# Splitting the row maxima without a negated copy, summing the two attention kinds by a reduction, one logarithm per pair of heads, and a new order of the tower's work

**Trace summary.** One profiled execution on the slowest core, in us unless ns is written; L12 is line 12 of the kernel. 1 busy time (PEld: TensorE's weight loads), 2 busy tenths in 40 slices (PEclk: granted clock), 3 DMA queues, 4 the chain that ended last, 5 costly groups with the idle time before them and its releaser, 6 DMA issues. The chain is left out here.

```text
span 4901.1 us, 101268 instructions
## 1 busy us (share of the span) xinstructions
PE 4476.3 (91%) x33408; PEld 3411.3 (70%) x33408; DVE 3386.5 (69%) x6503; ACT 2951.4 (60%) x4762; POOL 3005.0 (61%) x2508
## 2 busy tenths in 40 slices
PE   4999999989999998998998999864999999999998
PEld 3666666656666666665666666534999999999997
DVE  3787788878787887887887788752555555555554
ACT  1788888878887887887887788861222222222221
POOL 1566667767766776776776676754555555555553
PEclk9999999999999999999999999976999999999999
DMA  3332323322323232332323232302233233232222
GB/s 94 63 77 56 78 64 69 74 59 54 79 56 73 57 79 54 71 62 54 79 57 75 54 76 56 74 17 78 45 63 62 44 62 62 45 62 44 46 46 33
DMA packets 185692, 300.84 MB, mean 61 GB/s; under 512 B 38180, under 2 KB 158246, under 8 KB 171942
## 3 DMA queue, kind: packets, MB, share of 16 engines
q1 hardware_dynamic: 127910, 228.02, 21.1%
q0 software_dynamic: 57344, 67.41, 8.8%
HBM read 170.80 MB, written 123.21 MB: 60 GB/s over the span
## 5 line engine op out<-in xcount | busy, mean ns | idle before, releaser
L1638 ACT ACTIVATE h_f<-h_ps 128x512 f32<-128x512 f32 x512 | 305.4, 599 | 998.7 <-PE h_ps L1606 981.1
L1290 POOL TENSOR_TENSOR zb<-z_sb,b 128x512 f32<-128x512 f32 x512 | 545.9, 1066 | 540.2 <-DVE z_sb L1037 528.1
L1012 DVE TENSOR_REDUCE rmax<-b_ps 128x2 f32<-128x512 f32 x1024 | 700.5, 684 | 253.9 <-PE b_ps L613 247.8
L1540 POOL DMA_INDIRECT out<-eo,out_id x256 | 430.8, 1683 | 514.0 <-DMA out<-eo,out_id 324.0
L1294 POOL TENSOR_TENSOR u_sb<-zb,z_sb 128x512 f32<-128x512 f32 x512 | 651.5, 1272 | 117.6 <-POOL zb L1290 96.6
L1037 DVE TENSOR_SCALAR z_sb<-raw_ps 128x1024 int32<-128x1024 int32 x512 | 621.7, 1214 | 29.8 <-PE raw_ps L639 29.8
L861 ACT ACTIVATE p_sb<-sh_ps 128x1024 f32<-128x1024 f32 x512 | 521.3, 1018 | 160.6 <-PE sh_ps L639 151.4
L1618 PE MATMUL o_ps<-w_hi,ht_hi 128*128 128x256 f32 x2048 | 581.4, 284 | 0.0
L1618 PE MATMUL o_ps<-w_lo,ht_hi 128*128 128x256 f32 x2048 | 576.7, 282 | 0.0
L1618 PE MATMUL o_ps<-w_hi,ht_lo 128*128 128x256 f32 x2048 | 576.0, 281 | 0.0
L881 ACT ACTIVATE g_sb<-u_sb 128x1024 f32<-128x1024 f32 x512 | 541.2, 1057 | 16.2
(11 more groups left out here) (172 smaller groups left out, 10250.0 us busy)
## 6 DMA issues: line engine op xcount, KB each, us to landing
qk_dram<-qkp SPq DMA_DIRECT2D x384, 128.0 KB
q_stack<-qk_dram SPq DMA_DIRECT2D x384, 128.0 KB
k_stack<-qk_dram SPq DMA_DIRECT2D x64, 384.0 KB
xb<-in_x SPq DMA_DIRECT2D x64, 256.0 KB, 3.6
k_stack<-qk_dram SPq DMA_DIRECT2D x64, 256.0 KB
x_dram<-x SPq DMA_DIRECT2D x64, 256.0 KB, 2.6
out<-h SPq DMA_DIRECT2D x64, 256.0 KB, 4.1
w_raw<-in_w_experts SPq DMA_DIRECT2D x8, 2048.0 KB, 8.4
```

What stands on the lines that cost most here:

```text
L1012: dve.tensor_reduce(rmax[:, slot(h), :], b_ps[:, :].rearrange("p (l m) -> p l m", l=2), AX, ALU.max)\
L1290: pool.tensor_tensor(zb[:, :], z_sb[b][:, 1, :], b8[:, h:h + 1].broadcast_to((P, 512)), ALU.add)\
L1540: pool.indirect_dma_start(out=out, out_offset=bass.IndirectOffsetOnAxis(ap=out_id[q.b][:, j:j + 1], axis=0), in_=eo[q.b][:, j, :], in_offs ...
```

**Timings so far.**

| what | value |
|---|---|
| profiled execution | 4902.86 us |
| its span | 4901.1 us, mean granted TensorE clock 0.957 |
| 1000 to 2000 us (tower), busy of 1000 us | PE 914.88, DVE 791.83, ACT 802.71, POOL 681.04, granted clock 0.95 |
| 3400 to 4901 us (experts), busy of 1501 us | PE 1478.58 |
| a batch in the tower | 20 of the transposes of maxima in 1000 us |
| `g_sb<-u_sb`, ScalarE, 128x1024 | 1057 ns each |

**Task.**

```python
S = jnp.einsum('bhnd,bhmd->bhnm', Q, K) / dh ** 0.5
W_tau = jax.nn.softmax(S, axis=-1)
b_ = beta.reshape(1, H, 1, 1)
t_ = t.reshape(1, H, 1, 1)
W_sigma = 1.0 / ((1.0 + jnp.abs(S) / b_) ** 2 + t_ ** 2)
W_sigma = W_sigma / W_sigma.sum(axis=-1, keepdims=True)
tau = jnp.einsum('bhnm,bhmd->bhnd', W_tau, V)...
sigma = jnp.einsum('bhnm,bhmd->bhnd', W_sigma, V)...
f = 0.5 * tau + 0.5 * sigma
y = f @ Wo.T + bo
```

**Modification.** The maxima are multiplied by -1 into the first bf16 part directly; the remainder is formed from the maxima by one instruction with two operations; the second part is written by a reduction over an axis of length one, where a conversion stood. The two kinds of attention are added by a reduction over the axis of kinds, where an addition of two operands stood. The polynomial is rewritten as 1 + (slope z + offset)^2, so that both heads of a pair have the same constant and one logarithm covers both; GpSimd's first instruction becomes a multiply and add with a scalar for each partition. The orders of all engines in the tower are rewritten.

```diff
-                    dve.tensor_scalar(nmx[:, :, :], rmax[:, :, :], -1.0, None, ALU.mult).then_inc(s["nm_neg"], 1)
-                    need(dve, s["nm_neg"], n.before(1, 1))
-                    need(dve, s["mt_full"], n.before(1))
-                    dve.tensor_copy(part(0), nmx[:, :, :]).then_inc(s["nm_h"], 1)
+                    need(dve, s["mt_full"], n.before(1))
+                    dve.tensor_scalar(part(0), rmax[:, :, :], -1.0, None, ALU.mult).then_inc(s["nm_h"], 1)
                     need(dve, s["nm_h"], n.before(1, 1))
-                    dve.tensor_tensor(nmr[:, :, :], nmx[:, :, :], part(0), ALU.subtract).then_inc(s["nm_r"], 1)
+                    dve.scalar_tensor_tensor(out=nmr[:, :, :], in0=rmax[:, :, :], scalar=-1.0, in1=part(0),
+                                             op0=ALU.mult, op1=ALU.subtract).then_inc(s["nm_r"], 1)
                     need(dve, s["nm_r"], n.before(1, 1))
-                    dve.tensor_copy(part(1), nmr[:, :, :]).then_inc(s["nm_m"], 1)
+                    dve.tensor_reduce(part(1), nmr[:, :, :].rearrange("p h (l a) -> p h l a", a=1), AX, ALU.max).then_inc(s["nm_m"], 1)
...
-                    dve.tensor_tensor(f_n[:, :, t * 64:t * 64 + 64], nv[:, :, 0, :], nv[:, :, 1, :], ALU.add)\
+                    dve.tensor_reduce(f_n[:, :, t * 64:t * 64 + 64], ntv[:, :, :, :, :].rearrange("p l k h d -> p l (h d) k"), AX, ALU.add)\
...
-                    act.activation(u_sb[b][:, 0, :], z_sb[b][:, 0, :], ACT.Square, bias=b4[:, h:h + 1])\
+                    act.activation(u_sb[b][:, 0, :], z_sb[b][:, 0, :], ACT.Square, scale=slope[:, h:h + 1], bias=offset[:, h:h + 1])\
...
-                    act.activation(u_sb[b][:, 1, :], u_sb[b][:, 1, :], ACT.Ln, bias=c16[:, h + 1:h + 2])\
-                    act.activation(u_sb[b][:, 0, :], u_sb[b][:, 0, :], ACT.Ln, bias=c16t[:, h:h + 1])\
+                    act.activation(u_sb[b][:, :, :].rearrange("p j n -> p (j n)"), u_sb[b][:, :, :].rearrange("p j n -> p (j n)"),
+                                   ACT.Ln, bias=one[:, 0:1]).then_inc(s["l_ready"], 1)
...
-                    pool.tensor_tensor(zb[:, :], z_sb[b][:, 1, :], b8[:, h:h + 1].broadcast_to((P, 512)), ALU.add)\
+                    pool.tensor_scalar(zb[:, :], z_sb[b][:, 1, :], slope[:, h:h + 1], offset[:, h:h + 1], ALU.mult, ALU.add)\
...
-                    pool.tensor_tensor(u_sb[b][:, 1, :], zb[:, :], z_sb[b][:, 1, :], ALU.mult).then_inc(s["u_pool"], 1)
+                    pool.tensor_tensor(u_sb[b][:, 1, :], zb[:, :], zb[:, :], ALU.mult).then_inc(s["u_pool"], 1)
```

More of the change, by code:

```diff
@@ L242, in tower @@
         t_sb = sb("t_sb", [P, nh])
-        b8 = sb("b8", [P, nh])
+        slope = sb("slope", [P, nh])
         b4 = sb("b4", [P, nh])
-        c16t = sb("c16t", [P, nh])
-        c16 = sb("c16", [P, nh])
+        offset = sb("offset", [P, nh])
+        one = sb("one", [P, 1])
         eps = sb("eps", [P, 1])
@@ L388, in _ @@
             def _(dve):
-                fills = [(zero_f, 0.0), (ones_b[:, :], 1.0), (eps[:, :], EPS), (filled[:, :, :], 0.0)]
+                fills = [(zero_f, 0.0), (ones_b[:, :], 1.0), (eps[:, :], EPS), (one[:, :], 1.0), (filled[:, :, :], 0.0)]
                 fills += [(v[:, :, :, :], 0.0) for v in v_sb]
@@ L405, in _ @@
                 dve.tensor_tensor(ew_t[:, :, :], ew_t[:, :, :], mask_sb[:, :, :], ALU.mult).then_inc(s_d, 1)
-                dve.tensor_scalar(b8[:, :], beta_sb[:, :], 8.0, None, ALU.mult).then_inc(s_d, 1)
                 dve.tensor_scalar(b4[:, :], beta_sb[:, :], 4.0, None, ALU.mult).then_inc(s_d, 1)
+                dve.tensor_scalar(t_sb[:, :].bitcast(I32), t_sb[:, :].bitcast(I32), 0x7FFFFFFF, None, ALU.bitwise_and).then_inc(s_d, 1)
                 dve.wait_ge(s_d, 11)
-                dve.tensor_tensor(c16t[:, :], b4[:, :], t_sb[:, :], ALU.mult).then_inc(s_d, 1)
-                dve.tensor_tensor(c16[:, :], b4[:, :], b4[:, :], ALU.mult).then_inc(s_d, 1)
+                dve.tensor_scalar(t_sb[:, :], t_sb[:, :], 1e-6, None, ALU.max).then_inc(s_d, 1)
+                dve.wait_ge(s_d, 12)
+                dve.tensor_tensor(slope[:, :], b4[:, :], t_sb[:, :], ALU.mult).then_inc(s_d, 1)
+                dve.reciprocal(offset[:, :], t_sb[:, :]).then_inc(s_d, 1)
                 dve.wait_ge(s_d, 13)
-                dve.tensor_tensor(c16t[:, :], c16t[:, :], c16t[:, :], ALU.mult).then_inc(s_d, 1)
-                dve.wait_ge(s_d, 14)
-                dve.tensor_tensor(c16[:, :], c16[:, :], c16t[:, :], ALU.add).then_inc(s_d, 1)
+                dve.reciprocal(slope[:, :], slope[:, :]).then_inc(s_d, 1)
             @block.scalar
@@ L425, in tower @@
             x1t_full x1t_ready qk_full qk_copied part_h part_r part_m part_l v_full v_ready
-            mx_full mx_ready nm_neg nm_h nm_r nm_m nm_r2 mparts_ready mt_full mt_ready
+            mx_full mx_ready nm_h nm_r nm_m nm_r2 mparts_ready mt_full mt_ready
             raw_full z_ready sq_ready zb_ready u_pool l_ready g_ready sh_full p_ready
@@ L497, in step @@
                         load_maxrow(i + 1)
+                    if has(i + -1, nb):
+                        store_x2(i + -1)
+                    if has(i + -1, nb):
+                        store_h2(i + -1)
                     if has(i + 3, nb):
                         store_qk(i + 3)
-                    if has(i + -1, nb):
-                        store_h2(i + -1)
                 load_x(Batch(0))
@@ L732, in on @@
                             what(i + d, *args)
-                    on(C, -1, shifted_scores, 3)
                     on(B, 2, den, 0)
-                    on(M, 0, max_scores, 8)
+                    on(M, 0, max_scores, 10)
                     on(B, 2, den, 1)
-                    on(C, -1, raw_scores, 6)
-                    on(C, -1, shifted_scores, 4)
+                    on(C, -1, raw_scores, 7)
+                    on(M, 0, max_scores, 11)
+                    on(C, -1, shifted_scores, 5)
                     on(C, -1, weighted, 1, 0)
-                    on(M, 0, max_scores, 9)
                     on(C, -1, weighted, 1, 1)
                     on(B, 2, num, 0)
-                    on(C, -1, shifted_scores, 5)
-                    on(M, 0, max_scores, 10)
+                    on(C, -1, shifted_scores, 6)
+                    on(M, 0, max_scores, 12)
+                    on(C, -1, weighted_transposed, 1)
+                    on(M, 0, raw_scores, 0)
                     on(B, 2, num, 1)
-                    on(C, -1, raw_scores, 7)
-                    on(C, -1, weighted_transposed, 1)
-                    on(B, 2, mix_out, 0)
[L750 to L761, removed]
+                    on(M, 0, max_scores, 13)
+                    on(C, -1, shifted_scores, 7)
+                    on(C, -1, weighted, 2, 0)
+                    on(C, -1, weighted, 2, 1)
+                    on(M, 0, max_scores, 14)
+                    on(B, 2, mix_out, 0)
                     on(M, 0, max_scores, 15)
@@ L764, in step @@
                     on(M, 0, raw_scores, 1)
+                    on(B, 2, mix_out, 1)
                     on(M, 0, keep_busy)
                     on(M, 0, max_transposed)
+                    on(M, 0, raw_scores, 2)
+                    on(C, -1, weighted, 3, 0)
+                    on(C, -1, weighted, 3, 1)
+                    on(X, 1, project_v)
+                    on(M, 0, raw_scores, 3)
+                    on(D, -2, x2_transposed)
+                    on(X, 1, max_scores, 0)
+                    on(M, 0, shifted_scores, 0)
@@ L767, in step @@
+                    on(A, 3, kv, 0)
+                    on(X, 1, max_scores, 1)
+                    on(M, 0, shifted_scores, 1)
+                    on(M, 0, raw_scores, 4)
+                    on(C, -1, weighted_transposed, 3)
+                    on(X, 1, max_scores, 2)
                     on(D, -2, logits)
-                    on(X, 1, project_v)
+                    on(M, 0, shifted_scores, 2)
+                    on(X, 1, max_scores, 3)
+                    on(B, 2, x1_transposed)
+                    on(X, 1, max_scores, 4)
@@ L769, in step @@
                     if counted:
                         positions(counted, i + -2 if D else None)
[L771 to L774, removed]
+                    on(M, 0, shifted_scores, 3)
                     on(B, 2, project, 0, counted)
-                    on(M, 0, raw_scores, 2)
-                    on(X, 1, max_scores, 0)
-                    on(C, -1, weighted_transposed, 3)
@@ L779, in step @@
-                    on(M, 0, shifted_scores, 1)
+                    on(X, 1, max_scores, 5)
+                    on(A, 3, kv, 1)
+                    on(X, 1, max_scores, 6)
+                    on(M, 0, raw_scores, 5)
+                    on(M, 0, weighted, 0, 0)
                     on(B, 2, project, 1)
-                    on(X, 1, max_scores, 1)
-                    on(M, 0, raw_scores, 3)
-                    on(A, 3, kv, 1)
+                    on(M, 0, raw_scores, 6)
+                    on(X, 1, max_scores, 7)
```

(139 more changed lines are left out.)

39 lines of the change are left out of this document (3 added, 36 removed).

**After the run.** The edit cost 1.1% of the run time.

The changed kernel took 4943.15 us (median of four runs, 4933.06 to 4962.2), the kernel before beside it 4893.51 us: ratio 1.0107, 95% interval 1.0082 to 1.0132. It is slower by about 50 us, where 120 us less were forecast.

What follows compares the result with a forecast made beforehand. TensorE's own work was taken to set the tower's pace, leaving its idle time, about 4 us per 50 us batch, to win. About 1.9 us less waiting over 64 batches, 120 us, led to 4,775 us, range 4,680 to 4,890.

Steps and rivals of the forecast that it cites:

- The 2.4 us go down by about 1.9.: In the tower, TensorE's 2.4 us wait per batch for the split maxima shrinks by about 1.9 us.
- the two conversions' successors: In the split of the maxima on VectorE: negation writing the high part, 360 ns; one-element reduction replacing the second conversion, 240 ns.
- Over 64 batches 120 us.: In the tower, the shorter wait for the split maxima, about 1.9 us per batch, saves 120 us over 64 batches.
- I count nothing: Off the path: additions free 1.1 us of VectorE per batch, logarithms about 0.4 us per pair on ScalarE; no gain counted.
- TensorE waits 3.5 us more per batch for a score bank or for the max row.: In the tower, the new order adds this wait, eats the gain and gives about 5,000 us; slower at 0.16.

**Why the prediction was wrong.**

**The main cause.** The new wait is for the max row, a DMA of 24 KB in three pieces that puts the negated maxima into the query stack. It lands behind 1.5 MB of stack loads, which are let go by the last shifted scores of the batch before. Counted from those scores, as a mean of the batches between 1000 and 3000 us, the row landed after 16.6 us in the kernel before and TensorE came to need it after 18.0, so it was there in time. In the changed kernel both moved: TensorE came 2.0 us earlier, after 16.0, and the row landed 1.9 us later, after 18.5. TensorE now stands still for the difference, 2.8 us per batch between 1000 and 2000 us, in one piece. Then its granted clock often fell: 0.50 in the 10 us behind a wait of 4.34 us, 0.91 in the stretch from 1000 to 2000 us against 0.95 before. With about half of the stack bytes left out (the queries of fifteen of the sixteen heads), and nothing else changed, the row landed after 15.7 us, the wait fell to 0.6 us per batch and the kernel took 4693.77 us in place of 4943.15. With twelve filler matmuls in the wait, which bring nothing forward but keep the clock at 0.99, it took 4802.07 us. So of the 249 us that half of the stack bytes give back, an estimated 141 are the low clock, if both runs act on the same loss.

**Why the row lands later.** The last stack load landed after 13.6 us before and 15.0 in the changed kernel, and the row some 0.5 us later behind it. This comes with the new orders: with the old ones and the changed instructions the row landed after 16.5 us, with the new orders alone after 17.5. The new order of the DMA queue makes the stack loads wait for the stores of the split queries and keys (48.3 us in 20 batches, before 1.3) and puts two stores of 256 KB behind the row; that one of these is the reason was not tested by itself.

**"The 2.4 us go down by about 1.9."** This is TensorE's wait per batch for VectorE, which splits the negated row maxima into three bf16 parts. Right for order and instructions together: the chain of the split maxima went from some 3 us to 1.0, and TensorE no longer waits for it at all. The estimates for the two conversions' successors were 360 and 240 ns, measured were 244 and 296.

**"Over 64 batches 120 us."** This is the step that failed. It took the time of one wait off each batch and put the next wait on the same path, the one for the max row, at nothing. Between two batches' shifted scores two chains ran side by side, the maxima on the engines and the stack loads with the row on the DMA engines. Before, the second was hidden under the first by 1.4 us, and TensorE waited only 2.0 us in 1000 us for the row. The change made the first chain shorter by 2.0 us and the second longer by 1.9, so the second set the end: 53.4 us of waiting for the row in place of the 48.2 us for the maxima, and a lower clock behind it.

**The credit was taken for the wrong part.** The prediction gave the shorter chain of the maxima to the changed instructions. In the new order without them the two conversions of that chain take 239 and 292 ns instead of some 1,000 and 1,277, so the order had already removed the hold-up. In the old order with the new instructions the hold-up moved to the instructions with two operands, 662 and 1073 ns, and 1.5 us of the wait stayed. The Trainium skill, "SBUF — State Buffer", section "Who interferes with whom", says that conversions can enter a mode in which they contend with GpSimd for a pair of ports that the two engines share, that an instruction with two inputs in SBUF contends with a GpSimd instruction that reads SBUF, and that a reduction never does on this chip. The traces agree: only the reduction kept its 296 ns in both orders, and in the kernel before each of the 17 long second conversions (over 600 ns, of 20) ran beside a GpSimd instruction and ended 93 to 100 ns after it.

**Each half alone gains, both together lose.** The instructions alone took 4843.3 us (ratio 0.992), the orders alone 4843.54 (0.9933), the two together 1.0107 times the time before. Each half left some other hold ahead of the row, 1.5 us for the maxima in the first, about 0.9 us for the transposed x2 in the second, and the wait for the row was 0.7 and 1.0 us per batch. The first shifted scores behind it were slow (0.9 us or more) in 4 of 41 and 9 of 41 batches, against 16 of 39 together. Taking both holds away put the idle time into one longer piece. In the combination the row also landed later, 18.5 us after the earlier scores against 16.5 with the instructions alone and 17.5 with the orders alone. Against the orders alone all of it is in the stack loads, which landed after 15.0 us in place of 14.0; what slows them is not settled.

**"I count nothing" for the other parts.** The addition as a reduction took 426 ns, as estimated (420). One logarithm took 1149 ns in place of two of 714, and the square rose from 717 to 807 ns, so ScalarE won about 0.19 us per pair and not 0.4. Neither shows as a loss: with the changed instructions in the old orders the kernel gained 0.8%, and in the changed kernel ScalarE waited 132.8 us of the stretch for the shifted scores.

**"TensorE waits 3.5 us more per batch for a score bank or for the max row."** The strongest way to a slower kernel was named rightly in kind, the max row, with a chance of 0.16. It was priced at about 5,000 us as bare waiting. Measured were 2.7 us more of waiting, and with them the same sum gives 4,948 us (4,775 + 64 x 2.7), close to the 4943.15 us of the kernel. That is luck in part: the sum has no term for the lower clock, which the run with fillers puts at about 141 us, and what made up for it is not shown.

**The queue was not it.** That the row is late because it stands behind the stack loads in one queue was the first explanation, and it fell: issued from ScalarE's queue it landed 6.1 us after its issue in place of 6.4, and the kernel took 4897.15 us. The Trainium skill, "DMA: Bandwidth & Descriptors", section "Issuing engines are not separate DMA queues", says that DMAs of different issuers end up on the same 16 engines and interleave there. The run agrees: the other queue brought the row only 0.3 us.

**What to carry to other kernels.**

Before a removed wait is booked as a gain, follow the path to its next meeting point and ask what else must have arrived there, and whether the change moves that too; here that was a small DMA behind large ones, which landed 16.6 us after the work that let them go, and 18.5 after the change. A wait of TensorE costs more than its length when the granted clock falls behind it: slow scores followed 13 of 27 waits of 2 us or more, and 3 of the 12 shorter ones. And when a change has two halves, run each alone: here both gained and the pair lost.

**What the runs showed of the hardware.**

- DMAs of 8 KB needed 6.4 us in the median from issue to landing behind 1.5 MB of loads from the same queue, and 6.1 us from another queue: a separate queue gave them hardly a way past. With about half of the bytes the wait for them fell from 2.8 to 0.6 us per batch.
- Matmuls that compute nothing made this kernel 141 us faster, because the granted clock stayed at 0.99 in place of 0.91.
- VectorE's short conversions changed by a factor of over four with the order alone: a conversion of 128x32 elements took 1,277 ns in the median in one order, beside a GpSimd instruction, and 292 in the other.
